# Polar rows with channels inside and one transfer for both batches; split maxima turned by transposes

## The diff under test

The doubled polar rows are stored as (batch, row, channel, column) and no longer as (batch, channel, row, column). A run of rows then has row and channel as one axis, and one transfer brings both batches. In attention the split maxima lie with the heads inside each tile of 128 queries, and four transposes of 128x128 take the place of sixteen matmuls of 128x32 against the identity. The turns of values and maxima are bounded below, so that no turn of the maxima is made for a group before the first (one was, at step -10 of each batch).

```diff
-    nm = g_.sb("nm", [P, 2, HPF, WT])
-    nmx = g_.sb("nmx", [P, 2, HPF, WT, DH], F32R)
+    nm = g_.sb("nm", [P, 2, WT, HPF])
+    nmx = g_.sb("nmx", [P, 2, WT, HPF, DH], F32R)
...
-                if n % PER_G == M_AT and n // PER_G + 1 < NG:
+                if n % PER_G == M_AT and 0 <= n // PER_G + 1 < NG:
...
                 for t in range(WT):
-                    for h in range(HPF):
-                        ins = nc.tensor.matmul(ps_c[h * DH:(h + 1) * DH, e % RING, t * P:(t + 1) * P],
-                                               nmx[:, g % 2, h, t].bitcast(F32), eye[:, :], start=True, stop=True)
+                    ins = nc.tensor.transpose(ps_c[:, e % RING, t * P:(t + 1) * P],
+                                              nmx[:, g % 2, t].bitcast(F32).rearrange("p h d -> p (h d)"), eye[:, :])
...
-                nc.vector.tensor_reduce(nm[:, g % 2, h, t:t + 1], ps_a[:, e % RING], AX_X, ALU.max, negate=True).then_inc(maxed, 1)
+                nc.vector.tensor_reduce(nm[:, g % 2, t, h:h + 1], ps_a[:, e % RING], AX_X, ALU.max, negate=True).then_inc(maxed, 1)
...
-                high, low = (nmx[:, g % 2, :, :, k:k + 1].rearrange("p h t o -> p h (t o)") for k in range(2))
+                high, low = (nmx[:, g % 2, :, :, k:k + 1].rearrange("p t h o -> p t (h o)") for k in range(2))
...
-    packed_by = [16 * B * sum(len(pieces[k]) for k in range(n % XS, n + 1, XS)) for n in range(NU)]
+    packed_by = [16 * sum(len(pieces[k]) for k in range(n % XS, n + 1, XS)) for n in range(NU)]
...
                 for slot, row, n, at in pieces[k]:
-                    for b in range(B):
-                        sp.dma_start(xq[slot * C:(slot + n) * C, k % XS, b],
-                                     xd[b, :, row:row + n, at:at + W].rearrange("c r w -> r c w")).then_inc(q_in[k % XS], 16)
+                    sp.dma_start(xq[slot * C:(slot + n) * C, k % XS],
+                                 xd[:, row:row + n, :, at:at + W].rearrange("b r c w -> (r c) b w")).then_inc(q_in[k % XS], 16)
...
-                        sp.dma_start(xd[b, :, half * ROWS:(half + 1) * ROWS, k * W:(k + 1) * W], xin[b, :, r0:r0 + ROWS, :]).then_inc(doubled, 16)
+                        sp.dma_start(xd[b, half * ROWS:(half + 1) * ROWS, :, k * W:(k + 1) * W],
+                                     xin[b, :, r0:r0 + ROWS, :].rearrange("c r w -> r c w")).then_inc(doubled, 16)
...
-    xd = dram("polar_rows", (B, C, 2 * ROWS, 2 * W))
+    xd = dram("polar_rows", (B, 2 * ROWS, C, 2 * W))
```

More of the change, by code:

```diff
@@ L640, in attention @@
             turn["keys", n, 0], turn["keys", n, 1] = len(turn), len(turn) + 1
-        if n % PER_G == V_AT and n // PER_G + 1 < NG:
+        if n % PER_G == V_AT and 0 <= n // PER_G + 1 < NG:
             turn["values", n // PER_G + 1] = len(turn)
-        if n % PER_G == M_AT and n // PER_G + 1 < NG:
+        if n % PER_G == M_AT and 0 <= n // PER_G + 1 < NG:
             turn["maxima", n // PER_G + 1] = len(turn)
```

## What the kernel has to compute

```python
# layer 0: attention over W, per batch, channel and head (8 heads of 32)
q = _rope(split_heads(_conv(_mcl(x, Wq, bq), q_conv_w, q_conv_b, 3)))
k = _rope(split_heads(_conv(_mcl(x, Wk, bk), k_conv_w, k_conv_b, 3)))
v = split_heads(_conv(_mcl(x, Wv, bv), v_conv_w, v_conv_b, 3))
qk = jnp.einsum('bceqd,bcekd->bceqk', q, k) / math.sqrt(h)
a = jax.nn.softmax(qk, axis=-1)
o = jnp.einsum('bceqk,bcekd->bceqd', a, v)
return _conv(_mcl(o, Wo, bo), o_conv_w, o_conv_b, 0)
# layer 1: a two-layer perceptron per channel
# layers 2 and 3: a 3x3 convolution sampled on the sphere
gx, gy = compute_maps(H, W, ky, kx, stride=1, dilation=1)
v = bilinear_sample(x, gx, gy)     # near the poles the columns are shifted far
y = jnp.einsum('bchwk,ock->bohw', v, weight.reshape(out_c, in_c, ky * kx)) + bias
# the program
x = x + L0(_gn(x)); x = x + L1(_gn(x)); x = x + L2(_gn(x)); x = x + L3(_gn(x))
```

## Baseline

| what | value |
| --- | --- |
| median of three runs | 2684.82 us |
| the profiled execution's own time | 2677.65 us |
| its span | 2676.0 us |
| granted TensorE clock, mean | 0.914 |
| TensorE matmuls, busy | 2203.1 us (82%) |
| VectorE, busy | 1439.0 us (54%) |
| ScalarE, busy | 914.5 us (34%) |
| chain of waits, largest line | SyncE queue L1446, 3% (3.4% in the finer list) |
| last chain, a residual issue (L1462, 104 rows) | 0.78 to 0.99 us |
| stretch 2140 to 2400 us ("sa"): TensorE, VectorE busy | 199.78, 193.74 us |
| stretch 2400 to 2676 us ("sb"): TensorE, VectorE busy | 203.10, 179.61 us |
| the same stretches: granted clock | 0.88, 0.86 |

### Profiler output for the unedited kernel

How to read it: one execution, slowest core, us unless ns; L and a number is a source line. 1 busy time by engine, 2 the same in 40 slices (tenths; PEclk the granted TensorE clock), 3 DMA queues, 4 the chain that set the end, 5 groups by cost and what they waited for, 6 DMA issues and landing times. The chain is left out here.

```text
span 2676.0 us, 38779 instructions
## 1 busy us (share of the span) xinstructions
PE 2203.1 (82%) x13964; PEld 1498.7 (56%) x13964; DVE 1439.0 (54%) x2221; ACT 914.5 (34%) x1701; POOL 914.1 (34%) x652
## 2 busy tenths in 40 slices
PE   1993969999788999964579999999999668865887
PEld 1783844444574444431157877777787445543555
DVE  3442446777245777522535435444544559865865
ACT  1330005555202555500044534444454223312331
POOL 2220054765005667310013322322332335523543
PEclk9996969999896999987889999999999878987989
DMA  5653920110480111055944234334323245524543
GB/s 179 205 207 105 243 73 25 49 45 25 123 211 25 49 37 49 17 182 159 322 162 146 95 130 145 104 121 143 134 93 130 70 130 166 186 68 142 175 156 105
DMA packets 153684, 329.83 MB, mean 123 GB/s; under 512 B 23450, under 2 KB 39578, under 8 KB 145306
## 3 DMA queue, kind: packets, MB, share of 16 engines
q1 hardware_dynamic: 123066, 276.32, 32.4%
q10 hardware_dynamic: 28160, 43.00, 5.0%
q0 software_dynamic: 2304, 8.39, 0.8%
HBM read 234.69 MB, written 80.38 MB: 118 GB/s over the span
## 5 line engine op out<-in xcount | busy, mean ns | idle before, releaser
L863 DVE TENSOR_REDUCE at_nm<-at_ps_a 128x1 f32<-128x512 f32 x512 | 326.3, 679 | 190.1 <-PE at_ps_a L716 190.1
L1278 DVE TENSOR_TENSOR ml_f_low<-ml_f,ml_f_high 128x512 fp32r<-128x512 f32 x128 | 176.8, 1381 | 388.3 <-ACT ml_f_high L1253 388.3
L807 ACT ACTIVATE at_pt<-at_ps_c 128x512 f32<-128x512 f32 x512 | 278.1, 595 | 229.5 <-PE at_ps_c L733 229.5
L1327 POOL TENSOR_TENSOR ml_ht_low<-ml_hf,ml_ht_high 128x512 fp32r<-128x512 f32 x128 | 165.7, 1294 | 543.1 <-ACT ml_hf L1250 543.1
L1199 PE MATMUL ml_ps_o<-ml_f_high,ml_ht_high 128*128 128x512 f32 x512 | 201.4, 393 | 18.6 <-POOL ml_ht_low L1327 9.8
L1249 ACT ACTIVATE ml_ht_high<-ml_ps_h,ml_b1t 128x512 fp32r<-128x512 f32 x128 | 88.3, 690 | 375.4 <-PE ml_ps_h L1188 342.3
L1188 PE MATMUL ml_ps_h<-ml_xt_high,ml_f_high 128*128 128x512 f32 x512 | 205.2, 401 | 10.8 <-issue 7.4
L557 PE MATMUL cv_ps_pc<-at_taps,cv_z 128*128 128x96 f32 x1248 | 155.5, 285 | 66.6 <-DMA cv_z<-z_scratch 66.4
L1188 PE MATMUL ml_ps_h<-ml_xt_high,ml_f_low 128*128 128x512 f32 x512 | 201.9, 394 | 0.0
L1188 PE MATMUL ml_ps_h<-ml_xt_low,ml_f_high 128*128 128x512 f32 x512 | 201.8, 394 | 0.0
L1199 PE MATMUL ml_ps_o<-ml_f_low,ml_ht_high 128*128 128x512 f32 x512 | 199.9, 390 | 0.0
(11 more groups left out here) (214 smaller groups left out, 5118.4 us busy)
## 6 DMA issues: line engine op xcount, KB each, us to landing
ml_f<-in_L_conv_fc_weight SPq DMA_DIRECT2D x64, 1024.0 KB, 4.9
cv_z<-z_scratch SPq DMA_DIRECT2D x104, 384.0 KB, 8.1
z_scratch<-pj_z SPq DMA_DIRECT2D x64, 384.0 KB, 2.3
at_ts<-at_q SPq DMA_DIRECT2D x64, 256.0 KB, 2.5
sa_xw<-x SPq DMA_DIRECT2D x36, 256.0 KB, 5.0
sb_xw<-x SPq DMA_DIRECT2D x36, 256.0 KB, 4.8
pj_x<-in_x SPq DMA_DIRECT2D x4, 2048.0 KB, 15.9
attended<-at_osb SPq DMA_DIRECT2D x32, 256.0 KB, 2.0
```

The source lines that it names most:

```text
L807: nc.scalar.activation(pt[:, t, h], ps_c[:, e % RING], ACT.Exp).then_inc(emptied, 1)
L863: nc.vector.tensor_reduce(nm[:, g % 2, h, t:t + 1], ps_a[:, e % RING], AX_X, ALU.max, negate=True).then_inc(maxed, 1)
L1278: nc.vector.tensor_tensor(f2p[1][:, s % 2], f2[:, s // CH % 2, s % CH], f2p[0][:, s % 2].bitcast(F32), ALU.subtract).then_inc(f2_low, 1)
L1327: nc.gpsimd.tensor_tensor(hT[1][:, s % 2], hf[:, s % 2], hT[0][:, s % 2].bitcast(F32), ALU.subtract).then_inc(h_low, 1)
```

## A guess before measuring

The prediction took the sync queue to be short in the two spherical stages; 56 us there and 7 us in attention sum to 63 us, shaded for reappearing waits to 2628 us, range 2600 to 2660.

## On the chip

Change in run time: -3.7%.

The kernel after takes 2583.86 us (median of four runs, 2580.48 to 2585.02) against 2683.52 us before, a ratio of 0.9628 (95% interval 0.9609 to 0.9647).

A forecast was written before the change was run, and what follows sets the result against it.

The forecast's parts named there:

- The SyncE queue is what is short: Spherical stages: 204 small loads a stage at 0.594 us median take about 121 us of roughly 260 to 276 us.
- halving the number of issues: Spherical stages: one transfer for both batches leaves 102 issues at 0.65 us, 66 us, freeing some 55 us of queue time each.
- The new layout moves the same 2 KB rows: Copy of the polar rows: its new layout moves the same 2 KB rows and was given nothing.
- The two spherical stages give 56 us: Spherical stages: about 32 us from the last and 24 us from the other, as waits for split pairs shrink.
- give-back: Spherical stages: part of the freed idle time becomes the next wait, VectorE behind TensorE or POOL behind coefficients.
- Attention is worth 7 us: Attention: 0.4 us for 30 turns, 12 us at most, perhaps only 0.2 us showing; 7 us with two turns dropped.

## Afterwards

### Why the prediction was wrong

The forecast was 2628 us (2600 to 2660); the kernel takes 2583.86 us. The direction was right, the reason for most of it was not.

**The main cause is that row and channel now merge into one axis in each small load of polar rows.** Most loads fetch two rows of eight channels. In the old order (channel, then row) the transfer ran over rows first; its outer axis was 2, and 2 of the 16 DMA engines carried it. In the new order row and channel are one axis of 16, and all 16 engines carry it. Keeping the new order in memory but adding an unused ninth channel, so that the two axes don't merge, brought the kernel from 2604.02 us back to 2671.16 us (ratio to the kernel before 0.9971), with the same 204 issues a stage and the same bytes.

The merge did two things, and no run has one of them without the other, so how the 67 us divide between them is not shown. The data landed sooner: before, ScalarE could start on 16 loads of the last stage 7.7 us after the last of them was issued, with the ninth channel 7.4 us, with the merged axis 1.5 us. In 2 us in which only loads of two rows were issued, packets took 13.4% of the time of the sixteen engines, which is two engines busy all along. The median load of coefficients landed 7.3, 6.2 and 3.7 us after its issue. And the issue got cheaper: 0.594, 0.603 and 0.420 us at the median, some 35 us of SyncE's queue for 204 loads. The second is not a matter of the number of engines alone: before, a load of fourteen rows, on 14 engines, took 0.83 us to issue.

The counts of packets agree exactly with this spread. Each engine that takes part writes one small packet for the completion: 204 added loads of four bytes raised the queue's packets by 408 (124978 to 125386), one of data and one of completion each. A stage has 140 loads of two rows, 20 of three, 20 of four, 16 of one, 4 of five and 4 of fourteen. If a transfer takes the largest number of engines up to 16 that divides its outer axis, these are 624 completions a stage in the old order (2, 3, 4, 8, 5 and 14 engines) and 3032 in the new (16, 12, 16, 8, 10 and 16). For two stages the difference is 4816, and the 16 transfers that write the doubled copy of the polar rows go from 8 to 16 engines: 128 more. The sum, 4944, is 28394 - 23450, the packets under 512 B with the new layout and two transfers less those before. With one transfer for both batches a stage has half of 3032, 1516, and the difference is 2 x (1516 - 624) + 128 = 1912, which is 25362 - 23450.

The Trainium skill has this rule on the page "DMA: Bandwidth & Descriptors", section "Why a DMA increments its semaphore by 16 and not by 1": the generator takes the slowest dimension that is not 1 on both sides, and the largest k up to 16 that divides them. The packet counts agree with it. The same section says that the issuing sequencer itself writes the 16 - k increments of the engines not used. The times of issue here don't follow that count: the load on 14 engines, with two increments left to write, took longer (0.83 us) than the median load, mostly on 2 (0.594 us).

**Step by step:**

- *The SyncE queue is what is short, and halving the number of issues frees 55 us a stage.* The number of issues as the lever is the step that failed. With the new layout and still 204 issues a stage the kernel took 2604.02 us, and with one transfer for both batches, 102 issues, 2610.38 us, which is no gain. A kernel with those 102 loads and 102 more of four bytes took 2585.75 us. The freed time itself was larger than forecast: an issue for both batches took 0.423 us and not 0.65, so 78 us and not 55 of the 121 us a stage were free. But with the axes merged it bought nothing more: in the last stage the queue waited 46.9 us for residual buffers with 102 issues, and 25.3 us with 204. That the queue was short in the kernel before is not refuted. From 2439 to 2560 us it issued one transfer behind the other, and the merge shortened its work too; but it was filled with loads that were dear to issue and landed late, and it was their form and not their number that cost time.
- *The new layout moves the same 2 KB rows and is worth nothing.* This term, put at nothing, failed as well, and it is the larger miss: the bytes were the same, the number of engines and the time of an issue were not. The layout with two transfers is worth 76.9 us (2680.89 to 2604.02), of which 9.0 us remain when the axes are kept apart (2680.16 to 2671.16).
- *The two spherical stages give 56 us, as part of VectorE's waits for the split pairs (high and low parts of the packed polar rows) becomes the next wait.* The size was off: they gave 74.3 us between the two profiles. That 56 us came as near as this was luck, as they were to come from the number of issues. The wait of VectorE for the pairs went from 59.4 to 1.6 us in the last stage and from 41.3 to 1.4 us in the other. A give-back did come, 17.6 us of busy time on VectorE in the last stage (178.40 to 195.99 us) and 13.9 us on GpSimd, but less than was allowed for. The granted clock rose with it from 0.86 to 0.92 in the last stage, and TensorE's busy time fell from 202.79 to 191.30 us.
- *Attention is worth 7 us: 0.2 to 0.4 us for each of 30 turns, and two turns less.* The mechanism was right, the size low. A turn of the maxima now holds the next step 0.67 us and not 0.99 us, 0.32 us for each. The trace has 34 turns before (1088 matmuls, 32 a turn) and 32 after (128, 4 a turn), so two more than the 30 counted were made cheaper. The stage fell by 11.4 us, and with the code behind it put back to its old place the attention part was worth 10.3 us (2669.88 against 2680.16 us).
- *What was not in the sum:* the experts' stage, which the change doesn't touch, fell from 781.3 to 770.5 us. Their stage loads 13 instruction packets where it loaded 31, and the granted clock between 1527 and 1912 us is 1.00 in the kernel with the attention part alone, against 0.97 to 1.00 before. Adding 128 waits on a semaphore that is already up to each batch's attention brought back 31 packets and a stage of 780.5 us, so the gain goes with how often the experts' code is loaded, and not with attention's work.

### What to carry to other kernels

Before pricing a transfer by its bytes or by its issue, ask over how many engines it is spread: order the axes, in memory and in the tile, so that the outermost one of the access pattern is a multiple of 16, and merge short axes into it. Here the sign was a stretch in which the DMA share stood at one or two tenths while the issuing queue was busy without a break, and the count of packets under 512 B told how many engines took part. Count the time of all issues, and not only their number: the same 204 loads took 0.594 us each at the median in one form and 0.420 us in another. A stage that the diff doesn't touch can move when code ahead of it gets shorter; compare its instruction packets before giving the gain to the change.

### What the hardware showed that was not expected

- The issue of a small transfer got cheaper when its axes merged: 0.594 us at the median before, 0.420 us with row and channel in one axis. Doubling the bytes of the transfer left it at 0.423 us. A load of fourteen rows took 0.83 us with 224 KB before and 0.32 us with 448 KB after.
- Two saturated engines delay what uses all sixteen: the loads of coefficients, whose own form never changed, landed 7.3 us after their issue at the median before, and 3.7 us after it when the small loads were spread.
- VectorE and GpSimd got slower in the kernel after. In the last stage the low rows, which read two tiles in SBUF, went from 580 to 752 ns each and GpSimd's products from 951 to 1057 ns, while the reduction, which reads one, stayed at 1250 and 1248 ns. The Trainium skill, page "SBUF — State Buffer", section "Who interferes with whom", says that a VectorE instruction with two SBUF inputs contends with a GpSimd instruction that reads SBUF, and that a reduction does not; these rows agree. Loads that come in time don't bring this by themselves: with the new layout and two transfers VectorE waited only 12.4 us for the pairs in that stage, and the low rows took 566 ns and the products 906 ns.
- 128 waits of TensorE ahead of attention's work in each batch, which do nothing, changed the stage behind by 10.4 us (770.1 to 780.5 us), with 13 or 31 instruction packets.
- A kernel with 102 useless transfers of four bytes a stage was 24.6 us faster than without them (2585.75 against 2610.38 us). This is not explained.
